# Attention scores in pairs on four PSUM banks, with the first chunk alone, in a two-layer conditioned transformer

### What does this kernel compute?

```python
# layer 0
qkv = (modulate(layernorm(x), shift_msa, scale_msa) @ qkv_w + qkv_b).reshape(n, t, 3, H, DH)
attn = softmax(einsum('nthd,ntkd->nthk', q * scale, k))
x = x + gate_msa * (einsum('nthk,ntkd->nthd', attn, v).transpose(0, 2, 1, 3).reshape(n, t, d) @ proj_w + proj_b)
x = x + gate_mlp * mlp(modulate(layernorm(x), shift_mlp, scale_mlp))          # exact gelu
# layer 1
q, k = rmsnorm(q, qg), rmsnorm(k, kg)                                         # per head
attn = softmax(einsum('bhqd,bhkd->bhqk', q * HEAD_DIM ** -0.5, k))
x = x + tanh(gate_msa) * (o @ proj_w.T + proj_b)
x = x + tanh(gate_mlp) * mlp(modulate(rmsnorm(x), scale_mlp, shift_mlp))      # tanh gelu
```

### What was edited?

Chunks of scores alternate between banks S0/S1 and V0/V1. The first chunk of a step stands alone, ahead of two pieces of `down`; the others come in pairs where their order allows it. The products with v now go to one bank per group (S0, S1, V0, V1), in one run of four at layer 0 and in two runs of two at layer 1. In a step with late heads the first transposes follow `down(1)`, where they stood ahead of the first chunk. ScalarE's order follows; VectorE's `gated(O, 0)` moves ahead of the last `qk_low`.

```diff
+def score_banks(u, k):
+    if layer_of(u) == 0:
+        return (S0, V0, S0, V0)[k]
+    return (S0, V0, S0, V0, V0, S0, V0, S0)[k]
...
 # ScalarE
-                act.activation(prob[:, at:at + 2, :], ps[:, S0:S1 + 1, :], ACT.Exp).then_inc(exp_done, 1)
+                bank = score_banks(u, k)
+                act.activation(prob[:, at:at + 2, :], ps[:, bank:bank + 2, :], ACT.Exp).then_inc(exp_done, 1)
...
+                if is_unit(S):
+                    act.preload_act_table_set(EXP_SET)
+                    exps(S, 0)
                 if late_heads:
                     qk_high(X, 0)
+                if is_unit(O):
+                    o_high(O)
                 if is_unit(S):
-                    act.preload_act_table_set(EXP_SET)
-                chunk(0)
-                if is_unit(O):
-                    o_high(O)
+                    exps(S, 1)
                 if late_heads:
                     qk_high(X, 1)
...
+                if is_unit(S):
+                    exps(S, 2)
                 if late_heads:
                     qk_high(X, 2)
...
 # VectorE
+                if is_unit(O):
+                    gated(O, 0)
                 if late_heads:
                     qk_low(X, 2)
-                if is_unit(O):
-                    gated(O, 0)
...
 # TensorE, max_scores
                 elif k == 1:
                     wait(pe, exp_done, base)
+                    wait(pe, osb_done, 4 * (u - 1) + 2 if u > 0 else 0)
...
 # TensorE, scores
-                else:
-                    pe.wait_ge(exp_done, base + k)
+                elif k == 1:
+                    if is_unit(u - 1):
+                        pe.wait_ge(orow_done, 2 * u)
+                    pe.wait_ge(v_done, 2 * min(u + 2, NU))
+                elif layer_of(u) == 0 or k <= 3:
+                    pe.wait_ge(exp_done, base + k - 1)
+                elif k == 5:
+                    pe.wait_ge(osb_done, 4 * u + 2)
+                else:
+                    pe.wait_ge(exp_done, base + (4, 4, 5, 6)[k - 4])
...
 # TensorE, prob_v
-                bank, at = (V0, V1)[g % 2], (g // 2) * TOK
+                bank = (S0, S1, V0, V1)[g]
-                    pe.wait_ge(exp_done, n_chunks(u) + g + 1)
+                    pe.wait_ge(exp_done, n_chunks(u) + (3, 3, 4, 4)[g])
-                    pe.wait_ge(exp_done, n_chunks(u) + 2 * g + 2)
+                    pe.wait_ge(exp_done, n_chunks(u) + (4, 4, 7, 8)[g])
...
 # TensorE, step
                 if is_unit(O):
                     o_transpose(O)
+                if is_unit(S):
+                    scores(S, 0)
+                down(0)
+                down(1)
                 if late_heads:
                     heads_transpose(X, 0)
-                chunk(0)
-                down(0)
                 if is_unit(O):
                     o_transpose_back(O)
+                if is_unit(S):
+                    scores(S, 1)
+                    scores(S, 2)
                 if late_heads:
                     heads_transpose(X, 1)
-                chunk(1)
-                down(1)
+                down(2)
+                if is_unit(O):
+                    project(O, 0)
+                if is_unit(O) and not second:
+                    project(O, 1)
+                if is_unit(S):
+                    scores(S, 3)
                 if late_heads:
                     heads_transpose(X, 2)
-                if is_unit(O):
-                    project(O, 0)
-                chunk(2)
-                down(2)
-                if is_unit(O):
+                if is_unit(O) and second:
                     project(O, 1)
-                chunk(3)
...
                 down(3)
-                if is_unit(S):
+                if second:
                     prob_v(S, 0)
+                    prob_v(S, 1)
+                    scores(S, 4)
...
-                chunk(4)
                 down(4)
-                chunk(5)
+                if second:
+                    scores(S, 5)
+                    scores(S, 6)
                 down(5)
-                if is_unit(S):
-                    prob_v(S, 1)
+                if first:
+                    for g in range(4):
+                        prob_v(S, g)
...
-                chunk(6)
+                if second:
+                    scores(S, 7)
                 down(6)
-                chunk(7)
                 down(7)
-                if is_unit(S):
+                if second:
                     prob_v(S, 2)
-                if is_unit(S):
                     prob_v(S, 3)
```

More of the change, by code:

```diff
@@ L698, in o_copy @@
                 wait(act, ot_ps, 2 * u)
-                act.activation(o_sb[:, g, :], ps[:, (V0, V1)[g % 2], (g // 2) * TOK:(g // 2 + 1) * TOK], ACT.Copy).then_inc(osb_done, 1)
+                act.activation(o_sb[:, g, :], ps[:, (S0, S1, V0, V1)[g], 0:TOK], ACT.Copy).then_inc(osb_done, 1)
             def o_high(u):
@@ L749, in step @@
                 R, X, S, O, G = n + 2, n + 1, n, n - 1, n - 2
[L751 to L757, removed]
-                late_heads = is_unit(X) and layer_of(X) == 1
+                late_heads = is_unit(X) and layer_of(X) == 1
+                first = is_unit(S) and layer_of(S) == 0
+                second = is_unit(S) and layer_of(S) == 1
+                if is_unit(S):
+                    act.preload_act_table_set(EXP_SET)
+                    exps(S, 0)
                 if late_heads:
                     qk_high(X, 0)
-                if is_unit(S):
-                    act.preload_act_table_set(EXP_SET)
-                chunk(0)
                 if is_unit(O):
                     o_high(O)
+                if is_unit(S):
+                    exps(S, 1)
                 if late_heads:
                     qk_high(X, 1)
-                chunk(1)
+                if n == 0:
+                    load_wproj(0)
+                if is_unit(S):
+                    exps(S, 2)
                 if late_heads:
                     qk_high(X, 2)
-                chunk(2)
-                if n == 0:
-                    load_wproj(0)
-                chunk(3)
                 if is_unit(S):
+                    exps(S, 3)
+                if second:
                     o_copy(S, 0)
-                chunk(4)
+                    o_copy(S, 1)
+                    exps(S, 4)
                 if is_unit(R):
@@ L787, in step @@
                     rest_high(w1_raw, 0, QKW, (3, 8)[layer_of(O)])
-                chunk(5)
-                if is_unit(S):
+                if first:
+                    o_copy(S, 0)
                     o_copy(S, 1)
+                if second:
+                    exps(S, 5)
+                    exps(S, 6)
                 if O in (0, 8):
                     w1_high(0)
-                chunk(6)
+                if second:
+                    exps(S, 7)
+                if first:
+                    o_copy(S, 2)
+                    o_copy(S, 3)
                 if is_unit(O):
@@ L1441, in scores @@
                         for half in range(2):
-                            ins = pe.matmul(ps[:, (S0, S1)[half], c * P:(c + 1) * P], tile_group(half, 1, 4 * k + c, KSUM),
+                            ins = pe.matmul(ps[:, bank + half, c * P:(c + 1) * P], tile_group(half, 1, 4 * k + c, KSUM),
                                             tile_group(half, 0, 4 * k + c, KSUM), start=True, stop=True)
@@ L1449, in scores @@
                             rows = slice(64 * half, 64 * half + KSUM)
-                            ins = pe.matmul(ps[:, (S0, S1)[half], t * TOK:(t + 1) * TOK],
+                            ins = pe.matmul(ps[:, bank + half, t * TOK:(t + 1) * TOK],
                                             stack[rows, par, 1, k * TOK + t * P:k * TOK + (t + 1) * P],
@@ L1458, in prob_v @@
                 base = 2 * n_chunks(u)
-                bank, at = (V0, V1)[g % 2], (g // 2) * TOK
[L1460 to L1463, removed]
-                        pe.wait_ge(v_in[par], 16 * (u // 2 + 1))
[L1465 to L1468, removed]
-                    pe.wait_ge(exp_done, n_chunks(u) + g + 1)
+                bank = (S0, S1, V0, V1)[g]
+                if layer_of(u) == 0:
+                    if g == 0:
+                        pe.wait_ge(v_in[par], 16 * (u // 2 + 1))
+                    pe.wait_ge(exp_done, n_chunks(u) + (3, 3, 4, 4)[g])
                     for half in range(2):
                         for c in range(4):
-                            to = ps[32 * c:32 * c + 32, bank, at:at + TOK].rearrange("p (h f j) -> p f h j", f=2, j=8)[:, half, :, :]
+                            to = ps[32 * c:32 * c + 32, bank, 0:TOK].rearrange("p (h f j) -> p f h j", f=2, j=8)[:, half, :, :]
                             ins = pe.matmul(to, v_sb[:, par, H * half + 4 * g + c, :],
@@ L1479, in prob_v @@
                             h = 4 * g + j
-                            ins = pe.matmul(ps[32 * j:32 * j + 32, bank, at:at + TOK], v_sb[:, par, t * H + h, :],
```

(1 more changed line is left out.)

### What did one profiled run look like?

How to read it: one execution, slowest core, us unless ns; L and a number is a source line. 1 busy time by engine, 2 the same in 40 slices (tenths; PEclk the granted TensorE clock), 3 DMA queues, 4 the chain that set the end, 5 groups by cost and what they waited for, 6 DMA issues and landing times.

```text
span 748.7 us, 14720 instructions
## 1 busy us (share of the span) xinstructions
PE 671.1 (90%) x5630; PEld 573.7 (77%) x5630; DVE 434.7 (58%) x854; ACT 407.6 (54%) x703; POOL 288.9 (39%) x299
## 2 busy tenths in 40 slices
PE   8896869799999998688989898998989899999977
PEld 7774758698988887577867777787777878778766
DVE  4542643555665664656866768576675857555230
ACT  2225465455555564635556676656666565656622
POOL 4201137424242424425252557515344251524333
PEclk7868788999999999889999999999999999999999
DMA  7545647544545557203232532322303032220100
GB/s 213 123 91 124 169 129 143 97 123 72 136 78 134 92 130 153 51 2 92 76 86 72 154 103 96 91 69 74 88 26 106 31 92 53 74 72 10 40 25 17
DMA packets 110611, 67.46 MB, mean 90 GB/s; under 512 B 41307, under 2 KB 108701, under 8 KB 110542
## 3 DMA queue, kind: packets, MB, share of 16 engines
q1 hardware_dynamic: 105334, 61.88, 33.6%
q10 hardware_dynamic: 5208, 4.65, 2.3%
HBM read 30.27 MB, written 7.11 MB: 50 GB/s over the span
## 4 chain that ended last, share of the span: by engine, by line
PE 53%; DVE 14%; SPq 10%; ACT 7%; issue 6%; POOL 5%; DMA 4%; ACTq 0%; POOLq 0%; DVEq 0%
PE ps L1522 11%; PE ps L1303 11%; PE ps L1504 7%; SPq L348 5%; PE ps L1346 4%; PE ps L1480 3%; SPq L332 3%; PE ps L1450 3%; DVE mx L1031 2%; POOL qk_row L491 2%; DVE rs L1017 2%; PE ps L1409 2%; PE ps L1417 2%; PE ps L1260 2%; ACT prob L694 1%
## 5 line engine op out<-in xcount | busy, mean ns | idle before, releaser
L483 POOL TENSOR_TENSOR g_lo<-g_y,g_hi 128x768 fp32r<-128x768 f32 x48 | 87.7, 1835 | 181.1 <-ACT g_hi L718 181.1
L1504 PE MATMUL ps<-hs,w 128*128 128x256 f32 (+1 forms) x1008 | 135.3, 289 | 6.5 <-ACT g_y L713 3.6
L1504 PEld LDWEIGHTS ps<-hs,w 128*128 128x128 f32 (+1 forms) x1008 | 125.5, 191 | 13.0 <-ACT g_y L713 6.5
L694 ACT ACTIVATE prob<-ps 128x1024 f32<-128x1024 f32 x96 | 98.4, 1025 | 66.3 <-PE ps L1442 34.7
L1522 PE MATMUL ps<-w,g_hi 128*128 128x288 f32 x576 | 127.3, 307 | 0.1
L1522 PEld LDWEIGHTS ps<-w,g_hi 128*128 128x128 f32 x576 | 95.2, 192 | 4.6 <-POOL g_lo L483 0.3
L713 ACT ACTIVATE g_y<-ps 128x256 f32<-128x256 f32 x144 | 54.6, 382 | 69.7 <-PE ps L1504 64.7
L1522 PE MATMUL ps<-w,g_lo 128*128 128x288 f32 x288 | 89.2, 310 | 0.0
L1031 DVE TENSOR_REDUCE mx<-ps 128x4 f32<-128x1024 f32 x64 | 75.1, 1218 | 7.1 <-PE ps L1417 7.1
L1303 PE MATMUL ps<-wqkv,hs 128*128 128x288 f32 (+1 forms) x448 | 74.8, 320 | 3.4 <-ACT qk_row L662 3.4
L1303 PEld LDWEIGHTS ps<-wqkv,hs 128*128 128x128 f32 (+1 forms) x448 | 66.3, 204 | 7.3 <-ACT qk_row L662 3.6
(11 more groups left out here) (139 smaller groups left out, 1162.8 us busy)
## 6 DMA issues: line engine op xcount, KB each, us to landing
stack<-qk_h SPq DMA_DIRECT2D x124, 126.0 KB
stack<-qk_l SPq DMA_DIRECT2D x62, 126.0 KB
w_raw<-in_w SPq DMA_DIRECT2D x6, 432.0 KB, 5.2
xp<-in_x SPq DMA_DIRECT2D x16, 144.0 KB, 4.1
v_scratch<-qk_row SPq DMA_DIRECT2D x16, 144.0 KB, 2.9
v_sb<-v_scratch SPq DMA_DIRECT2D x8, 288.0 KB, 5.4
xr<-in_x SPq DMA_DIRECT2D x8, 288.0 KB, 3.0
gate_a<-gates_scratch SPq DMA_DIRECT2D x16, 144.0 KB, 3.5
```

Source lines behind the costliest of these rows:

```text
L483: pool.tensor_tensor(g_lo[:, 3 * j:3 * j + 3, :], g_y[:, (u + j) % 2, :, :], g_hi[:, 3 * j:3 * j + 3, :].bitcast(F32), ALU.subtract).then_ ...
L694: act.activation(prob[:, at:at + 2, :], ps[:, S0:S1 + 1, :], ACT.Exp).then_inc(exp_done, 1)
L1504: ins = pe.matmul(ps[:, (W0, W1)[m % 2], 0:TOK], w1[0:rows, b, m * P:(m + 1) * P], hs[0:rows, 1, a, :], start=(n == 0), stop=(n == len(PAS ...
```

### How fast was the old version?

| | us |
|---|---|
| median of 3 runs (lowest, highest) | 745.96 (744.9, 753.07) |
| the profiled execution's own time | 750.97 |
| its span | 748.7 |
| TensorE busy | 671.1 (90%) |
| VectorE busy | 434.7 (58%) |
| ScalarE busy | 407.6 (54%) |
| GpSimd busy | 288.9 (39%) |
| mean granted TensorE clock | 0.944 |

### What was predicted before the run?

TensorE, busy for 90% of the span, was taken as the bound, with stack copies binding the second layer's next maxima. The terms -7 - 3 - 3 + 2 = -11 us, some lost to new waits, gave 737.0 us, range 727 to 747.

### Faster or slower?

| | before | after |
|---|---|---|
| median us (lowest, highest, runs) | 746.97 (744.9, 753.07, 4) | 762.56 (761.34, 765.12, 4) |
| span of the profiled execution | 748.7 | 761.5 |
| mean granted TensorE clock | 0.944 | 0.917 |

A forecast was written before the change was run, and what follows sets the result against it.

The forecast's parts named there:

- The copies bind the second layer: Second layer: the maxima wait for the 24 stack copies, so 2.8 us saved per step return as idle time there.
- The transposes start about 1 us later: Second layer: work put ahead of the head transposes delays their start, and the stack copies behind them, by about 1 us.
- The slack ahead of the maxima is about 0.8 us: Second layer: with some 2 us for the copies' landing, only about 0.8 us was spare before the next unit's maxima.
- The first layer gains about 7 us: First layer: one run of products with v, fewer score switches and shorter waits save about 1 us in seven steps.
- the steps without down pieces 3 more: Steps without a down product: half of the 5.8 us that products with v wait on exp goes, 3 us.
- 0.35 forecast: First layer: one run of four for the products with v saves about 0.35 us.
- Seven steps bound by the copies, and the last one keeps its 3 us: Second layer: seven steps change by 0 to +0.5 us each; the last, without a next unit, keeps its 3 us gain.
- The strongest way to the other side: Landing takes 3 us, transposes come 1.5 us later; second layer loses 1.5 us in seven steps, first gains little: 752 us.
- The sum of -11 us: Whole kernel: -7 - 3 - 3 + 2 = -11 us of the profiled kind, some lost to new waits: 737 us.

### Why was the prediction wrong?

Main cause: the slowdown comes from where the change puts the first head transposes of the second layer. They start 2.6 us later in the step, the 24 copies that are issued behind them on one queue (19 us) end 2.5 us later, and TensorE, which got through its own work earlier, idles 27.5 us in eight steps ahead of the matmuls for the row maxima and then, in most steps, runs part of the next stretch at half clock. With the transposes put back in front (on TensorE and on ScalarE), and nothing else, the kernel took 740.0 us, against 762.6 for the changed kernel; the kernel before took 751.1 on that chip. The first effect (+10.2 us up to the maxima) more than uses up what the rest of the change gained, and the second (about 9 us) makes the kernel slower than before: with the gaps filled so that the clock held, the kernel took 755.3 us.

- The copies bind the second layer, so the filled waits come back as idle time ahead of the maxima: right, and the right chain. The wait for the copies went from 1.5 to 27.5 us.
- The transposes start about 1 us later: this is the step that failed. It was 2.6 us, since the second piece of the down product, `down(1)`, needs the second piece of its low-part operand `g_lo`, and GpSimd makes that only behind the rows of the same transposes: TensorE waited up to 1.8 us for it (11.3 us in seven steps). In the step read, 1.73 of the 2.77 us of delay are this wait, and the other 1.04 are what was forecast. The trace of before showed the `g_lo` run of 3.6 us starting just behind the rows; the forecast has no term for it. With only `down(1)` moved behind the transposes they started 2.7 to 2.9 us into the step and the kernel took 742.0 us.
- The slack ahead of the maxima is about 0.8 us, with 2 us for the landing of the last copy: mis-sized. The maxima start 1.2 us after the last copy's issue where they wait for it, which the one such wait in the trace of before showed too (1.21 us). Before they started 2.8 us after it in the step read (2.0 to 3.4 in six others), so the slack there was 1.6 us. The copies ended 2.84 us later; less the slack that is the measured 1.25 us. By these numbers (an estimate) a delay of 1 us would have cost that step nothing.
- The clock was not in the sum. The idle time stood there in one piece of 2.7 to 5.2 us, and the granted clock behind it was 0.50 to 0.73 over 6 us in six of eight steps of the trace. That is about 8.9 of the second layer's loss of 20.8 us. With 12 useless matmuls in that gap it was 1.00 and the kernel took 755.3 us (754.5 on another chip, where the changed kernel took 763.2). The Trainium skill, "TensorE: Matmul & The Clock Gate", section "HAM oscillation — how this bites in real kernels", tells of a matmul kernel in which each wait for a DMA lets the gate fall, so that the work behind it starts cold. By that section each gap ahead of the maxima would have been a second price on top of the wait; the trace agrees in six of the eight steps (31 matmuls in 6 us at 0.50, where the same step with the transposes put back has 52 at 1.00) and not in the other two, where the clock stayed at 1.00.
- The first layer gains about 7 us, the steps without down pieces 3 more: nearly right. Up to the first step with late heads the trace is 8.1 us shorter (executions of kernels that are alike up to there reach it within some 7 us of each other, at 324.9 to 331.4 us with the change and at 335.8 and 338.1 without). The four groups of products with v take 1.96 us as one run of 64 matmuls, where 0.65, 0.65 and 1.08 stood before (0.42 us less; 0.35 forecast). Three undisturbed steps together took 110.2 and no longer 112.3 us, 0.7 a step.
- Seven steps bound by the copies, and the last one keeps its 3 us: there were eight such steps. The one in which the first unit of the second layer is stacked while scores of the first layer run has late heads too; it was 4.5 us longer. The last step with scores has no head transposes, so their wait was never in it, and it gained 1.2 us.
- The strongest way to the other side (the transposes come 1.5 us later, the second layer loses 1.5 us in seven steps, 752 us) had the right mechanism; it lacked the `g_lo` wait and the clock.
- The sum of -11 us is what the change gave with the transposes put back in front (740.0 against 751.1 us), but that is in part chance: in that trace 10.9 us were gained up to the first step with late heads and 6.5 in the parts up to the maxima, and 3.7 were lost behind them. A gain up to the maxima was not forecast.

What stays open: why the clock stayed at 1.00 behind waits of 2.78 and 3.02 us and fell behind one of 2.68 us; in a second trace of the changed kernel it stayed behind 2.62, 2.69 and 2.96 us and fell behind 2.63 and 2.99. One of eight timed runs of the changed kernel took 751.0 us at a mean clock of 0.938, the others 761.3 to 765.1 at 0.917 to 0.925, so the clock's share differs from run to run, and that one run lies within the spread of the kernel before on its chip (744.4 to 753.2).

### What carries over to other kernels?

When work is moved ahead of an instruction, look up the semaphore that the moved work waits for, and where its producer stands in its own engine's order: here 1.7 us of a delay of 2.8 us came from a GpSimd operation queued behind the very one that the transposes needed. If a long chain of issues hangs behind an instruction (24 copies, 19 us), its start is the deadline of the step, and only what fits into its present wait may go in front; in seven of eight steps the first chunk and one down piece did, with the copies 0.3 us later at most. Idle time gathered into one piece of some 3 us ahead of matmuls can cost more than the same time in short pieces (the clock fell behind 11 of 16 such waits in two traces of the changed kernel): fill it, split it, or count half clock behind it.

### What did the runs show of the hardware?

- In the eight traces of this case the granted clock fell behind 16 of 21 single TensorE waits of 2.2 to 5.2 us ahead of the maxima (to 0.50 to 0.73 over the next 6 us); the five behind which it stayed at 1.00 were of 2.6 to 3.0 us. Behind the shorter waits at that place, up to 1.6 us, it stayed at 1.00 each time. The total of the idle time does not decide: with the late transposes alone in the kernel before, TensorE idled 31.3 us up to the maxima of the eight steps, the longest listed piece 1.7 us, and the clock behind the maxima was 1.00 in all eight; with one down piece behind the transposes it idled 29.0 us and the clock fell in three.
- Twelve matmuls of 128x512 of no use in the gap took 3.0 us, held the clock at 1.00 behind it in all eight steps of both traces, and saved 7 to 9 us over eight steps, by medians. Beside the one run of the changed kernel in which the clock mostly held (751.0 us) they saved nothing.
- Where the maxima waited for the copies they started 1.2 to 1.3 us after the last one's issue ended, in every step of every trace.
